# A two-layer chunked attention: the key mask on GpSimd, layer 1's sums and statistics a period later

## The chip, the cores and the metric

The kernel runs on one core of a Trainium2 chip. The metric is the device time of one execution in microseconds (us); lower is better. Five engines work side by side, each with its own instruction queue: PE (TensorE, matmuls), DVE (VectorE), ACT (ScalarE), POOL (GpSimd) and SP (SyncE), which only issues transfers here. They wait for one another by semaphores.

## The reference, cut to what matters

Two layers of the same form are applied to x (16 x 256 x 2048). Both take queries, keys and values from the same context tensor, so the layers' attention parts don't depend on each other; only the residual sums and the normalisations do.

```python
def layer(x, ctx, masks, W_in, b_in, W_out, b_out):
    q, k, v = split(ctx.transpose(0, 2, 1) @ W_in.T + b_in)      # 256 channels, 8 heads of 32
    # chunks of 64 time steps: qh, kh, vh are [batch, chunk, 64, head, 32]
    scores = einsum('bnqhd,bnkhd->bnhqk', qh, kh) / sqrt(32)
    scores = scores + where(masks > 0, 0.0, -1e9)                # by key
    attn = softmax(scores, axis=-1)
    out = einsum('bnhqk,bnkhd->bnqhd', attn, vh) @ W_out.T + b_out
    out = out.transpose(0, 2, 1) * masks + x
    mu, var = mean(out, axis=2), mean((out - mu)**2, axis=2)     # over all 2048 time steps
    return (out - mu) * rsqrt(var + 1e-5)
x = layer0(x, ctx, ...); x = layer1(x, ctx, ...)
```

## The kernel before, in words

The 16 batches are cut into 64 blocks of 512 time steps, four to a batch. One **period** i of the software pipeline handles block i in two **units**, u = 2i (layer 0, l=0) and u = 2i+1 (layer 1, l=1). The order on each engine is written out by hand, and engines meet only through semaphores. The names `L...` are line numbers of the kernel before.

- **PE** (`pe_unit`, L445) does in each unit: the second attention product of unit u-2 (`attend`, L440), the scores of unit u (`score`, L422), the projections of q and k of unit u+1 (`fill_qk`), the projection of its v in two halves (`fill_v`), and the output projection of unit u-2 (`fill_out`). All projections are matmuls of line L328; a product in float32 is made of three passes over a high and a low part (`ctx_hi`, `ctx_lo`). The second half of v waits until ACT has stored q (L517), since both use one bank. `score` waits until DVE has taken the last output projection out of its banks (`w_taken`).
- **DVE** (`dve_block`, L726) does in each unit: the transpose of the probabilities of unit u-1 (L676), twice mask-and-maximum (L662, L670), the low part of the attended values (`o_lo`, L652), twice sum and reciprocal (L680, L684), and `take_out` (L691), which takes the output projection of unit u-2 out of PSUM in two instructions. In l=1 it also makes the key mask `key_neg` of the next block (`make_key_neg`, L637, two instructions), the statistics of layer 0 (`statistics(0, ...)`, L706, ahead of `take_out`) and those of layer 1 for a block four blocks back (`statistics(1, ...)`, at the unit's end). After the last block of a batch `aggregate` (L713 to L721) turns the batch's statistics into mean and variance.
- **POOL** (`pool_block`, L903) subtracts the maximum (`shift`, L866, twice), multiplies by the reciprocal (`divide`, L871, twice), splits the next context block (`ctx_lo`, L861, end of l=0), adds x (`add_x`, L881, start of l=1) and adds layer 1's output to the normalised layer 0 (`add_residual`, L887, end of l=1). `inverse_std` (L896, L900) follows `aggregate` once a batch.
- **ACT** (`act_unit`, L554) moves v, the attended values (`o_hi`), k and q out of PSUM, takes the exponentials (L530), splits `ctx_hi` (L504), and normalises in place with two instructions a block (L547): layer 0's in l=1, layer 1's in l=0, each between q and k or q and the second exponential.
- **SP** issues the transfers in its own order: eight small ones that finish the transpose (`softT`), x, the next key mask, the store of a finished block (`store_out`, which waits for `norm1_done`), the masks and the next context block. Results sit in a ring of eight blocks (`res`); `add_x` of a block waits until the block eight earlier is stored (`out_stored`).

Statistics need whole batches, so block r's layer-0 normalisation comes four periods after its sum (`LAG`), and its layer-1 normalisation eight.

Of the kernel before, what the change touches and what calls it, by code (L numbers as in the profile page):

```python
# [30 lines left out]
P = 128  # L31
# [23 lines left out]
def build_attention(nc, x, ctx_in, mask, w_in_t, b_in, w_out_t, b_out, out):  # L55
# [9 lines left out]
    with ExitStack() as es:  # L65
# [110 lines left out]
        dve_waited, pe_waited = sem("dve_waited"), sem("pe_waited")  # L176
# [148 lines left out]
        def _(pe):  # L325
# [48 lines left out]
            def fill_qk(u, l, m, bank):  # L374
# [6 lines left out]
                project(l, 1 - bank, m, bank, (k_filled, q_filled)[bank])  # L381
# [63 lines left out]
            def pe_unit(i, l):  # L445
# [53 lines left out]
        def _(act):  # L499
# [54 lines left out]
            def act_unit(i, l, n=None, norm0=False, norm1=False):  # L554
                def normalise_meanwhile(m):
                    if l == 0 and norm1:
                        normalise(1, i - 1 - RES_RING, n - 1, m, norm1_done)
# [16 lines left out]
                if l == 0 and exists(i + 1, BLOCKS):  # L574
                    split_ctx_hi(i + 1)

# [56 lines left out]
        def _(dve):  # L633
            def make_key_neg(i):
                dve.wait_ge(keymask_loaded, 32 * (i + 1))
                for s in range(SIDES):
                    nc.vector.tensor_scalar(key_neg[:, s],  # L637
                                            key_mask[:, :, s * SQ:(s + 1) * SQ]
                                            .rearrange("p (f c) k -> p f c k", f=HALVES).unsqueeze(3)
                                            .to_broadcast([P, HALVES, HALF_PAIRS, KT, SQ]),  # L640
                                            0.0, NEG, ALU.is_le, ALU.mult).then_inc(key_neg_ready, 1)

# [14 lines left out]
            def mask_scores(u, l, hf):  # L657
                dve.wait_ge(scores_filled, u + 1)

# [66 lines left out]
            def dve_block(i, b=None, norm0=False, norm1=False, layers=range(LAYERS)):  # L726
                r = i - 1
                before = b is not None
                for l in layers:
# [6 lines left out]
                    if l == 1 and exists(i + 1, BLOCKS):  # L736

                        make_key_neg(i + 1)
# [7 lines left out]
                    if l == 1 and before:  # L746
                        dve.wait_ge(x_added, r + 1)
                        statistics(0, r, b)
                    if before:
                        if l == 1 and norm1:  # L750
# [6 lines left out]
                    if l == 1 and norm0:  # L757
# [215 lines left out]
```

## Time and profile before

| | |
|---|---|
| median of 3 runs | 2299.39 us (2297.49 to 2303.96) |
| the profiled execution | 2294.45 us |
| its span, first to last instruction | 2292.6 us |
| PE busy | 1991.0 us (87%) |
| DVE busy | 1927.1 us (84%) |
| POOL busy | 1443.3 us (63%) |
| ACT busy | 1127.4 us (49%) |
| mean granted clock of PE | 0.936 of full speed |

Span and busy times are of one profiled execution. A busy share is an average over the run; which engine sets the length of a period is read from a timeline of one period, where each row is one instruction (or a merged group), and the bracket at its end gives the idle time of the engine ahead of it and what ended it. A row of the view by windows gives each engine's busy time in a stretch, then PEclk, the share of full clock that PE was granted. Rows that say "issue" name no releaser.

### The profile page before, as it was taken

To read this page: it belongs to the slowest core of one execution; us is meant where nothing else is said; L and a number is where in the kernel's file an instruction comes from. 1 tells how busy PE (TensorE), PEld (TensorE's weight loads), DVE (VectorE), ACT (ScalarE), POOL (GpSimd) and SP (SyncE) were. 2 spreads that over 40 slices of the span, in tenths; PEclk is the share of its full clock that TensorE was granted. 3 is DMA by queue.
4 is the path that set the end of the run, shared out by engine and by line. 5 is a ranking of instruction groups with operands and counts; after the bars stand their busy time and mean duration, and the time that the engine had idled before them with its cause. 6 is when DMAs were issued, how large, how long until landed. Compare 5 with 4: busy or idle time off the path is not lost.

```text
span 2292.6 us, 95386 instructions
## 1 busy us (share of the span) xinstructions
PE 1991.0 (87%) x40460; PEld 1689.0 (74%) x40460; DVE 1927.1 (84%) x2198; ACT 1127.4 (49%) x1596; POOL 1443.3 (63%) x744
## 2 busy tenths in 40 slices
PE   8999888898888988889889889898898988988983
PEld 7887777777777777777777777777777777777772
DVE  6998888888888888888888888788888888888886
ACT  4445455445454454555544454454545554545443
POOL 4666666566566665665666666666666566666664
PEclk9999999999998999999999999998999989999996
DMA  4545345454454454545545455444554545444534
GB/s 123 127 122 124 93 124 136 109 133 111 119 140 109 124 127 115 135 107 127 138 109 124 118 126 133 103 124 122 123 133 108 126 128 118 124 123 122 133 97 139
DMA packets 156873, 279.35 MB, mean 122 GB/s; under 512 B 57008, under 2 KB 58288, under 8 KB 156848
## 3 DMA queue, kind: packets, MB, share of 16 engines
q1 hardware_dynamic: 156848, 279.02, 49.0%
q8 instruction: 15, 0.25, 0.0%
q14 instruction: 10, 0.08, 0.0%
HBM read 111.16 MB, written 33.55 MB: 63 GB/s over the span
## 4 chain that ended last, share of the span: by engine, by line
PE 29%; issue 27%; DVE 22%; POOL 17%; ACT 2%; POOLq 1%; DVEq 1%; SPq 0%; DMA 0%; ACTq 0%
PE proj L328 11%; PE scores L328 10%; DVE soft L662 7%; POOL res L887 6%; DVE key_neg L637 6%; POOL soft L871 5%; POOL soft L866 5%; PE scores L422 5%; PE att L440 4%; DVE o_lo L652 4%; DVE total L680 3%; ACT q L517 2%; DVE inv_total L684 1%; POOL rstd L896 1%; DVE stats L706 1%
## 5 line engine op out<-in xcount | busy, mean ns | idle before, releaser
L866 POOL TENSOR_TENSOR soft<-soft,top 128x1024 f32<-128x1024 f32 x256 | 490.6, 1916 | 524.6 <-DVE top L670 524.5
L871 POOL TENSOR_TENSOR soft<-soft,inv_total 128x1024 f32<-128x1024 f32 x256 | 486.3, 1915 | 239.1 <-DVE inv_total L684 239.0
L524 ACT ACTIVATE v<-proj 128x512 f32<-128x512 f32 x256 | 139.1, 595 | 560.8 <-PE att L440 559.3
L328 PE MATMUL proj<-w_in_lo,ctx_hi 128*128 128x256 f32 x1024 | 235.5, 315 | 190.3 <-ACT q L517 182.8
L530 ACT ACTIVATE soft<-soft 128x1024 f32<-128x1024 f32 x256 | 269.9, 1054 | 219.2 <-POOL soft L866 216.4
L328 PEld LDWEIGHTS proj<-w_in_lo,ctx_hi 128*128 128x128 f32 x1024 | 183.7, 211 | 218.5 <-ACT q L517 195.1
L328 PE MATMUL proj<-ctx_hi,w_in_lo 128*128 128x512 f32 x1022 | 335.9, 410 | 5.2 <-POOL ctx_lo L861 4.3
L680 DVE TENSOR_REDUCE total<-soft 128x16 f32<-128x1024 f32 x256 | 306.9, 1199 | 27.2 <-ACT soft L530 27.2
L328 PE MATMUL proj<-ctx_hi,w_in_hi 128*128 128x512 f32 x1022 | 321.7, 396 | 0.0
L328 PE MATMUL proj<-ctx_lo,w_in_hi 128*128 128x512 f32 x1022 | 321.0, 395 | 0.0
L670 DVE TENSOR_REDUCE top<-soft 128x16 f32<-128x1024 f32 x256 | 312.4, 1220 | 8.8
L662 DVE TENSOR_TENSOR soft<-scores,key_neg 128x1024 f32<-128x1024 f32 x256 | 309.7, 1210 | 10.6 <-PE scores L422 8.3
L676 DVE STREAM_TRANSPOSE soft<-soft 128x2048 f32<-128x2048 f32 x128 | 294.5, 2301 | 9.6 <-issue 4.9
L706 DVE BATCH_NORM_STATS2 stats<-res (+1 forms) x256 | 164.3, 684 | 143.0 <-POOL res L887 141.3
L510 ACT ACTIVATE k<-proj,bias_in 128x512 f32<-128x512 f32 x256 | 176.2, 688 | 185.8 <-PE proj L328 183.3
L422 PE MATMUL scores<-k,q 32*64 32x64 f32 x16384 | 204.3, 232 | 51.6 <-DVE att L691 42.6
L422 PEld LDWEIGHTS scores<-k,q 32*64 32x64 f32 x16384 | 189.7, 130 | 69.0 <-issue 61.8
L440 PEld LDWEIGHTS att<-softT,v 64*32 64x32 f32 x16384 | 171.1, 106 | 79.1 <-issue 79.0
L328 PE MATMUL proj<-w_in_hi,ctx_hi 128*128 128x256 f32 x1024 | 228.4, 308 | 0.0
L328 PE MATMUL proj<-w_in_hi,ctx_lo 128*128 128x256 f32 x1024 | 227.5, 307 | 0.0
L328 PEld LDWEIGHTS proj<-ctx_lo,w_in_hi 128*128 128x128 f32 x1022 | 193.5, 189 | 45.5
L328 PEld LDWEIGHTS proj<-ctx_hi,w_in_hi 128*128 128x128 f32 x1022 | 193.1, 189 | 44.7
(75 smaller groups left out, 3293.4 us busy)
## 6 DMA issues: line engine op xcount, KB each, us to landing
softT<-soft SPq DMA_DIRECT2D x1024, 128.0 KB, 2.4
mask<-mask_dram SPq DMA_DIRECT2D x128, 256.0 KB, 3.4
x_raw<-x_dram SPq DMA_DIRECT2D x64, 512.0 KB, 6.4
out_dram<-res SPq DMA_DIRECT2D x64, 512.0 KB, 2.7
ctx_raw<-ctx_dram SPq DMA_DIRECT2D x63, 512.0 KB, 6.6
key_mask<-mask_dram SPq DMA_DIRECT2D x128, 64.0 KB, 4.1
res<-w_in_t_dram SPq DMA_DIRECT2D x3, 256.0 KB, 5.6
res<-w_in_t_dram SPq DMA_DIRECT2D x1, 768.0 KB, 6.8
```

The lines of the kernel that those rows point to most:

```text
L328: mm = nc.tensor.matmul(dst, w, m, start=(j == 0), stop=(j == len(products) - 1))
L422: mm = nc.tensor.matmul(scored[c * CHUNK:(c + 1) * CHUNK, rt, :, p // HALF_PAIRS, (p % HALF_PAIRS) * KT + g, :], q_sb[rows, g, tok], k_sb[ ...
L440: mm = nc.tensor.matmul(att[d, c, col:col + CHUNK], v_sb[l][keys, p, g, d], softT[keys, :, p // HALF_PAIRS, rt, p % HALF_PAIRS, g, :], sta ...
L510: nc.scalar.activation(k_sb[:, m, :], proj[:, 0, :], ACT.Identity, bias=bias_in[:, l, KT + m:KT + m + 1]).then_inc(k_stored, 1)
L530: nc.scalar.activation(half_of(soft[l], hf), half_of(soft[l], hf), ACT.Exp).then_inc(exp_done, 1)
L662: nc.vector.tensor_tensor(soft[l][:, :, hf].rearrange("p s r c g k -> p s r (c g k)"), scored[:, :, :, hf].rearrange("p r s x k -> p s r ( ...
L670: nc.vector.reduce_max(top[:, l, hf, :], per_softmax(soft[l], hf), AX.XY).then_inc(topped, 1)
L676: nc.vector.transpose(flat, flat).then_inc(transposed, 1)
L680: nc.vector.reduce_sum(total[:, l, hf, :], per_softmax(soft[l], hf), AX.XY).then_inc(totalled, 1)
L706: nc.vector.bn_stats(stats[l][:, m, b, :], res[:, i % RES_RING, m, :]).then_inc(stats_done, 1)
L866: nc.gpsimd.tensor_tensor(by_side(soft[l], hf), by_side(soft[l], hf), per_key(top[:, l, hf, :]), ALU.subtract).then_inc(shifted, 1)
L871: nc.gpsimd.tensor_tensor(by_side(soft[l], hf), by_side(soft[l], hf), per_key(inv_total[:, l, hf, :]), ALU.mult).then_inc(divided, 1)
```

## The change

**GpSimd makes the key mask.** `make_key_neg` moves from DVE to POOL, between `shift` and `divide` of l=1; DVE's `mask_scores` waits for it. The function waits for the masks' last readers (`masked`) before it writes.

**Layer 1 is added, measured and aggregated a period later.** POOL issues `add_residual` at the start of l=0, with the index lowered by one, in place of the end of l=1. DVE's `statistics(1, ...)` moves from the end of l=1 to l=0, between the reciprocals and `take_out`. `aggregate` moves from between two periods into l=0 of the next batch's first period, behind those statistics, and `inverse_std` stands there between POOL's two `divide`.

**ScalarE normalises layer 1 at the end of l=0**, behind `ctx_hi`, instead of among k, q and the exponentials.

**PE's first projection of a fresh context block** does its four passes with `ctx_hi` ahead of the wait for `ctx_lo`, where it waited for both before the first.

```diff
-            def project(l, what, m, bank, filled):
+            def project(l, what, m, bank, filled, fresh=None):
                 cols = slice((what * KT + m) * P, (what * KT + m + 1) * P)
+                if fresh is not None:
+                    pe.wait_ge(ctx_hi_ready, fresh + 1)
+                    for k in range(KT):
+                        for j, w in enumerate((w_in_lo[l], w_in_hi[l])):
+                            nc.tensor.matmul(proj[:, bank, :], w[:, k, cols], ctx_hi[:, k, :],
+                                             start=(k == 0 and j == 0), stop=False)
+                    pe.wait_ge(ctx_lo_ready, fresh + 1)
+                    for k in range(KT):
+                        mm = nc.tensor.matmul(proj[:, bank, :], w_in_hi[l][:, k, cols], ctx_lo[:, k, :],
+                                              start=False, stop=(k == KT - 1))
+                    mm.then_inc(filled, 1)
+                    return
...
-                if l == 1:
-
-                    pe.wait_ge(ctx_lo_ready, i + 2)
                 for m in range(KT):
                     for bank in range(2):
-                        fill_qk(u + 1, 1 - l, m, bank)
+
+                        fill_qk(u + 1, 1 - l, m, bank, i + 1 if l == 1 and m == 0 and bank == 0 else None)
...
-                    if l == 0 and norm1:
-                        normalise(1, i - 1 - RES_RING, n - 1, m, norm1_done)
...
                 if l == 0 and exists(i + 1, BLOCKS):
                     split_ctx_hi(i + 1)
+                if l == 0 and norm1:
+                    for m in range(KT):
+                        normalise(1, i - 1 - RES_RING, n - 1, m, norm1_done)
...
             def mask_scores(u, l, hf):
                 dve.wait_ge(scores_filled, u + 1)
+                dve.wait_ge(key_neg_ready, SIDES * ((u - l) // 2 + 1) if isinstance(u, int) else u - l + SIDES)
...
-                    if l == 1 and exists(i + 1, BLOCKS):
-
-                        make_key_neg(i + 1)
...
+                    if l == 0 and added is not None:
+                        dve.wait_ge(res1_added, r - LAG)
+                        statistics(1, r - LAG - 1, added)
+                    if l == 0 and after is not None:
+                        after()
...
-                    if l == 1 and norm0:
-                        dve.wait_ge(res1_added, r - LAG + 1)
-                        statistics(1, r - LAG, b)
...
+            def make_key_neg(i):
+                pool.wait_ge(keymask_loaded, 32 * (i + 1))
+
+                reached(pool, masked, 4 * i)
+                pool.sem_inc(pool_waited)
+                for s in range(SIDES):
+                    nc.gpsimd.tensor_scalar(key_neg[:, s],
...
-            def pool_block(i, before=True, norm0=False, norm1=False):
+
+            def pool_block(i, before=True, added=False, recycled=False, after=None):
                 for l in range(LAYERS):
                     u = 2 * i + l
                     if l == 1 and before:
-                        add_x(i - 1, recycled=norm1)
+                        add_x(i - 1, recycled)
+                    if l == 0 and added:
+                        add_residual(i - 2 - LAG)
                     for hf in range(HALVES):
                         shift(u, l, hf)
-                    for hf in range(HALVES):
-                        divide(u, l, hf)
-                    if l == 1 and norm0:
-                        add_residual(i - 1 - LAG)
+                    if l == 1 and exists(i + 1, BLOCKS):
+                        make_key_neg(i + 1)
+                    divide(u, l, 0)
+                    if l == 0 and after is not None:
+                        after()
+                    divide(u, l, 1)
                     if l == 0 and exists(i + 1, BLOCKS):
                         split_ctx_lo(i + 1)
```

DVE, from the reciprocals of l=0 to the end of l=1 in the loop over a batch's blocks, before (lines of the kernel before; `att` is layer 1's output, `top` the maxima, `total` the sums):

```order
191 L684 RECIPROCAL inv_total<-total 128x16
194 L691 SCALAR_TENSOR_TENSOR masked_out<-scores,bias_out,mask 128x512
196 L691 SCALAR_TENSOR_TENSOR masked_out<-scores,bias_out,mask 128x512
197 L676 STREAM_TRANSPOSE soft<-soft 128x2048
...
206 L637 TENSOR_SCALAR key_neg<-key_mask 128x256 x2
...
216 L706 BN_STATS stats<-res 128x6
220 L691 SCALAR_TENSOR_TENSOR att<-scores,bias_out,mask 128x512
223 L691 SCALAR_TENSOR_TENSOR att<-scores,bias_out,mask 128x512
226 L706 BN_STATS stats<-res 128x6
228 L706 BN_STATS stats<-res 128x6
```

The same stretch after the change, with its own line numbers:

```order
342 L688 RECIPROCAL inv_total<-total 128x16
345 L710 BN_STATS stats<-res 128x6
347 L710 BN_STATS stats<-res 128x6
350 L695 SCALAR_TENSOR_TENSOR masked_out<-scores,bias_out,mask 128x512
352 L695 SCALAR_TENSOR_TENSOR masked_out<-scores,bias_out,mask 128x512
353 L680 STREAM_TRANSPOSE soft<-soft 128x2048
```

The key mask is gone from DVE, and the second pair of statistics stands ahead of `masked_out` in l=0 and no longer at the end of l=1.

POOL, one whole period in the loop over a batch's blocks, before:

```order
63 L866 TENSOR_TENSOR soft<-soft,top 128x2x512
65 L866 TENSOR_TENSOR soft<-soft,top 128x2x512
66 L871 TENSOR_TENSOR soft<-soft,inv_total 128x2x512 x2
68 L861 TENSOR_TENSOR ctx_lo<-ctx_raw,ctx_hi 128x1024
73 L881 TENSOR_TENSOR res<-masked_out,x_raw 128x1024
75 L866 TENSOR_TENSOR soft<-soft,top 128x2x512
77 L866 TENSOR_TENSOR soft<-soft,top 128x2x512
78 L871 TENSOR_TENSOR soft<-soft,inv_total 128x2x512 x2
82 L887 TENSOR_TENSOR res<-res,att 128x1024
```

And after:

```order
145 L903 TENSOR_TENSOR res<-res,att 128x1024
148 L882 TENSOR_TENSOR soft<-soft,top 128x2x512
150 L887 TENSOR_TENSOR soft<-soft,inv_total 128x2x512 x2
152 L877 TENSOR_TENSOR ctx_lo<-ctx_raw,ctx_hi 128x1024
157 L897 TENSOR_TENSOR res<-masked_out,x_raw 128x1024
159 L882 TENSOR_TENSOR soft<-soft,top 128x2x512
161 L882 TENSOR_TENSOR soft<-soft,top 128x2x512
164 L869 TENSOR_SCALAR key_neg<-key_mask 128x256 x2
165 L887 TENSOR_TENSOR soft<-soft,inv_total 128x2x512 x2
```

The addition into `res` stands between the same two neighbours of the cycle (the last `divide` of l=1 and the first `shift` of l=0), and the two instructions of the key mask are new between `shift` and `divide` of l=1.

In the first period of a batch the aggregation now stands inside l=0. On POOL:

```order
120 L882 TENSOR_TENSOR soft<-soft,top 128x2x512
121 L887 TENSOR_TENSOR soft<-soft,inv_total 128x2x512
123 L912 TENSOR_TENSOR rstd<-var_eps,minus_half 128x4
124 L916 TENSOR_TENSOR neg_mean_rstd<-neg_mean,rstd 128x4
125 L887 TENSOR_TENSOR soft<-soft,inv_total 128x2x512
```

Before, `rstd` and `neg_mean_rstd` stood behind the addition into `res`, ahead of the next period's first `shift`.

## Rows read from the trace of the kernel before

**Rows 1.** The waits of the whole run: us in total, times, longest.

```profile
PE proj L328 <- ACT q L517: 182.8, 58, 3.9
DVE stats L706 <- POOL res L887: 141.3, 59, 2.5
DVE masked_out L691 <- PE scores L328: 131.9, 122, 2.2
```

**Rows 2.** DVE's first transposes at period 5's and at period 62's layer-1 unit.

```profile
182.00 2.31 DVE L676 STREAM_TRANSPOSE soft<-soft 128x2048 f32<-128x2048 f32 x1
...
2199.66 2.30 DVE L676 STREAM_TRANSPOSE soft<-soft 128x2048 f32<-128x2048 f32 x1
```

**Rows 3.** DVE's timeline over one ordinary period.

```profile
1048.97 2.29 DVE L676 STREAM_TRANSPOSE soft<-soft 128x2048 f32<-128x2048 f32 x1
...
1060.38 0.25 DVE L684 RECIPROCAL inv_total<-total 128x16 f32<-128x16 f32 x1
1062.00 0.75 DVE L691 SCALAR_TENSOR_TENSOR masked_out<-scores,bias_out,mask 128x512 f32<-128x512 f32 x1 [1.36 <-PE scores L328]
...
1064.07 2.30 DVE L676 STREAM_TRANSPOSE soft<-soft 128x2048 f32<-128x2048 f32 x1
...
1071.19 2.23 DVE L637 TENSOR_SCALAR key_neg<-key_mask 128x256 f32<-128x256 f32 x2
...
1078.74 1.39 DVE L691 SCALAR_TENSOR_TENSOR att<-scores,bias_out,mask 128x512 f32 x2
1082.55 1.29 DVE L706 BATCH_NORM_STATS2 stats<-res  x2 [2.41 <-POOL res L887]
1083.75 2.30 DVE L676 STREAM_TRANSPOSE soft<-soft 128x2048 f32<-128x2048 f32 x1
```

**Rows 4.** PE's timeline in the same period: the second half of v.

```profile
1057.34 0.56 PE L328 MATMUL proj<-w_in_lo,ctx_hi 128*128 128x256 f32 x2 [3.03 <-ACT q L517]
```

**Rows 5.** View by windows: PE, PEld, DVE, ACT, POOL busy, PEclk, DMA share, GB/s.

```profile
122.00:152.00 30.00, 29.11 (x672) 24.92 (x660) 28.53 (x32) 14.85 (x21) 20.17 (x11) 1.00 0.51 127
...
1049.00:1083.70 34.70, 30.77 (x633) 26.21 (x632) 29.55 (x33) 17.56 (x26) 22.27 (x11) 0.95 0.52 125
```

**Rows 6.** PE's clock behind the wait of rows 4: window, PE busy, PEclk, DMA, GB/s.

```profile
1057.30:1060.70 3.40, 3.36 (x15) 0.55 0.46 167
```

**Rows 7.** Timelines of an early period, before layer 1 is added: DVE, then PE.

```profile
108.09 2.31 DVE L676 STREAM_TRANSPOSE soft<-soft 128x2048 f32<-128x2048 f32 x1
...
137.90 2.31 DVE L676 STREAM_TRANSPOSE soft<-soft 128x2048 f32<-128x2048 f32 x1
...
108.22 1.58 PE L422 MATMUL scores<-k,q 32*64 32x64 f32 x128 [0.73 <-DVE att L691]
138.01 1.58 PE L422 MATMUL scores<-k,q 32*64 32x64 f32 x128 [0.85 <-DVE att L691]
```

**Rows 8.** POOL's timeline in layer 1's unit of the ordinary period.

```profile
1071.35 1.92 POOL L866 TENSOR_TENSOR soft<-soft,top 128x1024 f32<-128x1024 f32 x1 [0.47 <-DVE top L670]
1076.22 3.79 POOL L871 TENSOR_TENSOR soft<-soft,inv_total 128x1024 f32<-128x1024 f32 x2 [2.96 <-DVE inv_total L684]
```

**Rows 9.** Prices: key mask (min/median/max ns), then groups (busy us, mean ns | idle).

```profile
L637 DVE TENSOR_SCALAR key_neg<-key_mask x128: 281/288/2036, 17.0 to 2207.0; 128x256 f32<-128x256 f32 x128
...
L530 ACT ACTIVATE soft<-soft 128x1024 f32<-128x1024 f32 x256 | 269.9, 1054 | 219.2 <-POOL soft L866 216.4
...
L920 POOL TENSOR_TENSOR ctx_lo<-ctx_raw,ctx_hi 128x512 fp32r<-128x512 f32 x2 | 2.5, 1273 | 5.8 <-ACT ctx_hi L583 5.8
...
L896 POOL TENSOR_TENSOR rstd<-var_eps,minus_half 128x4 f32<-128x4 f32 (+1 forms) x18 | 17.1, 948 | 59.3 <-DVE var_eps L721 59.3
```

**Rows 10.** A batch's end: DVE's last statistics, and POOL's second small operation behind the aggregation.

```profile
1153.10 1.29 DVE L706 BATCH_NORM_STATS2 stats<-res  x2 [2.42 <-POOL res L887]
...
1156.92 0.20 POOL L900 TENSOR_TENSOR neg_mean_rstd<-neg_mean,rstd 128x4 f32<-128x4 f32 x1
```

**Rows 11.** The stores of finished blocks, issue to landing.

```profile
DMA to landing us min/median/max: 2.7/2.7/4.7
```

More of the change, by code:

```diff
@@ L371, in project_values, with fill_qk @@
                            v_filled if j == 1 else None)
-            def fill_qk(u, l, m, bank):
+            def fill_qk(u, l, m, bank, fresh=None):
                 if m == 0:
@@ L380, in fill_qk @@
                     pe.wait_ge((k_stored, q_stored)[bank], 2 * u + 1)
[L381 removed]
+                project(l, 1 - bank, m, bank, (k_filled, q_filled)[bank], fresh)
             def fill_v(u, l, half):
@@ L722, in aggregate, with dve_block @@
                 v.then_inc(var_ready, 1)
-            def dve_block(i, b=None, norm0=False, norm1=False, layers=range(LAYERS)):
+            def dve_block(i, b=None, added=None, recycled=False, after=None, layers=range(LAYERS)):
                 r = i - 1
@@ L783, in _ @@
                 nc.vector.tensor_tensor(lo[:], raw, hi[:].bitcast(f32), ALU.subtract).then_inc(w_lo_ready, 1)
-            make_key_neg(0)
-            dve.wait_ge(key_neg_ready, SIDES)
             NB = BLOCKS_PER_BATCH
-            for i in range(2):
-                dve_block(i, i - 1 if i > 0 else None)
+            dve_block(0)
+            dve_block(1, 0)
             with dve.Fori(2, NB + 1) as i:
                 dve_block(i, dve.snap(i - 1))
-            aggregate(0, [0], 2 * NB)
-            with dve.Fori(0, NB) as b:
-                dve_block(b + NB + 1, b, norm0=True)
-            aggregate(1, [0, 1], 6 * NB)
-            with dve.Fori(2, BATCH - 1) as n:
-                with dve.Fori(0, NB) as b:
-                    dve_block(dve.snap(n * NB + b + 1), b, norm0=True, norm1=True)
-                aggregate(n, [0, 1], (4 * n + 2) * NB)
+            dve_block(NB + 1, 0, after=lambda: aggregate(0, [0], 2 * NB))
+            with dve.Fori(1, NB) as b:
+                dve_block(b + NB + 1, b, added=dve.snap(b - 1))
+            dve_block(2 * NB + 1, 0, added=NB - 1, recycled=True, after=lambda: aggregate(1, [0, 1], 6 * NB))
+            with dve.Fori(1, NB) as b:
+                dve_block(b + 2 * NB + 1, b, added=dve.snap(b - 1), recycled=True)
+            with dve.Fori(3, BATCH - 1) as n:
+                dve_block(dve.snap(n * NB + 1), 0, added=NB - 1, recycled=True,
+                          after=lambda: aggregate(n - 1, [0, 1], (4 * n - 2) * NB))
+                with dve.Fori(1, NB) as b:
+                    dve_block(dve.snap(n * NB + b + 1), b, added=dve.snap(b - 1), recycled=True)
             n = BATCH - 1
-            with dve.Fori(0, NB - 2) as b:
-                dve_block(b + n * NB + 1, b, norm0=True, norm1=True)
+            dve_block(n * NB + 1, 0, added=NB - 1, recycled=True,
+                      after=lambda: aggregate(n - 1, [0, 1], (4 * n - 2) * NB))
+            with dve.Fori(1, NB - 2) as b:
+                dve_block(b + n * NB + 1, b, added=dve.snap(b - 1), recycled=True)
             last, u = BLOCKS - 1, UNITS - 1
-            dve_block(last, NB - 2, norm0=True, norm1=True, layers=[0])
+            dve_block(last, NB - 2, added=NB - 3, recycled=True, layers=[0])
             transpose_soft(u - 1, 0)
```

51 lines of the change are left out of this document (26 added, 25 removed).

## The prediction

> **What bounds the kernel now.** I read the busy shares first (PE 87%, DVE 84%: neither is full, so waits count), then the waits. The largest on the two busy engines are PE on ACT for q, 182.8 us in 58 waits, DVE on POOL's addition into `res`, 141.3 us in 59, and DVE on PE's output projection, 131.9 us in 122 [rows 1]: the first two come once a period, the last twice. From period 5 to period 62 there are 57 periods in 2199.66 - 182.00 = 2017.7 us, or 35.40 us each [rows 2]; an ordinary one takes 34.8 us and the ones at a batch's end are longer.
>
> The period has a cause that the reader can see in DVE's timeline [rows 3]. Let T0 be the start of the transpose in l=0 (1048.97) and T1 that in l=1 (1064.07). DVE waits 1.36 us for PE ahead of `masked_out`, spends 2.23 us on the two key masks, and behind `att` stands still 2.41 us until POOL has added block i-5, to measure it. Meanwhile PE started on the scores as soon as `att` was taken (1080.1), so PE runs ahead of the softmax by the wait and the statistics, and pays later: its second half of v waits 3.03 us for q, which ACT stores only behind an exponential that DVE's maxima release [rows 4]. Behind that wait PE was granted 0.55 of full clock in the next 3.4 us, almost the 1.2 GHz level of the two (1.2 and 2.4) [rows 6], and its late output makes DVE's 1.36 us. So one bubble on DVE comes back as one on PE.
>
> The trace holds a natural experiment. In the early periods nothing is added for layer 1. There a period takes 137.90 - 108.09 = 29.8 us [rows 7] with PEclk 1.00, against 0.95 later [rows 5], though DVE still makes the key mask.
>
> **The change, part by part.**
>
> 1. Key mask off DVE. It takes its 2.23 us out of DVE's chain, nearly 2.2 from start to start. One of the pair takes 0.29 us and the other up to 2.04 [rows 9]; its slow one runs beside POOL's second `shift` [rows 3, 8]. Gain 2.2.
> 2. Statistics of layer 1 later. POOL's addition keeps its place in the cycle (only the loop's cut moves), but its reader now comes some 10 us later. The wait of 2.4 is gone from the end of l=1, and the statistics (1.2 from start to start) stand ahead of `masked_out`, where DVE waited 1.36 [rows 3]. Gain 2.4 + 1.2.
> 3. What becomes late next. DVE's wait for PE in l=0 was 1.36, and another 0.65 between the two `masked_out` (1062.00 + 0.75 to 1063.40): 2.0. Of this the statistics fill 1.2; the remaining 0.8 goes, since PE starts its scores with T0 now and no longer waits for q. Against it, in l=1 the key mask had covered the second exponential: POOL's second `shift` ends at 1073.27, T1 + 9.2 [rows 8], a normalisation of layer 0 may stand ahead, and the exponential takes 1.05 [rows 9], so its sum can start at about T1 + 10.5. DVE without the mask would be there at T1 + 9.7: `att` begins at T1 + 14.7, less the statistics (1.2), a sum and a reciprocal (about 1.5, an estimate) and the mask's 2.2. Cost 0.8. The two cancel.
>
> DVE's period: 34.8 - 2.2 - 2.4 - 1.2 - 0.8 + 0.8 = 29.0. PE's own period, without any wait, is 138.01 - 108.22 - 0.85 = 28.94 [rows 7], and that is a floor which this change doesn't touch. Both say 29.0. It is also what the early period gives: 29.8 less 2.2 for the mask, plus 1.2 for the statistics, plus waits of the size above. The split of the fresh projection moves two matmuls of six behind the other four: no work more, and four matmuls of room for `ctx_lo`. None of the large waits is for it [rows 1]. Gain 0.
>
> 4. Key mask on POOL. The trace has no TENSOR_SCALAR on POOL. Bounds from the nearest rows: POOL's 4-element product takes 0.20 us [rows 10], its `shift` over four times as many elements 1.92 [rows 8]. A 512-element subtraction takes 1.27 [rows 9]; half of that and a little fixed cost is 0.7, an estimate that I take: 1.4 for the pair. POOL is idle 2.96 there now [rows 8], but DVE comes to the reciprocal 2.2 sooner, so only 0.8 is left. What counts: `shift` ends at T1 + 9.2, the pair at T1 + 10.6, the two `divide` (3.79) at T1 + 14.4, and DVE wants to transpose at T1 + 14.6 (10.5 + 1.5 + 1.2 + 1.4). Hidden with 0.2 to spare, and PE's floor adds a little: I take 1.7 for the pair as the limit, and each us above it is paid in each of 62 periods.
>    [...]
>    By the rows POOL is busy 22.27 of 34.70 [rows 5], so I let the pair cost nothing beyond the margin.
> 5. Layer 1's normalisation at the end of ACT's l=0. ACT is idle there until PE has attended, so its two instructions are covered. But the block's store, and by the ring `add_x` eight blocks on, follow it. Behind the second exponential (T0 + 10.3, by the pace of l=1) stand `ctx_hi` and the two normalisations, together some 2.7 at no more than the exponential's 1.05 each: T0 + 13.0. With the landing of 2.7 [rows 11] the slot is free at T0 + 15.7, or T1 + 1.4. Before its first `shift` of l=1, at 1071.35 - 0.47 - 1.92 = 1068.96 or T1 + 4.9 [rows 8], POOL needs 2.4 for `add_x` (twice the 512-element price of rows 9), so it may start at T1 + 2.5. In time: 0.
> 6. Batch's end. Before, aggregation stood between periods. From the start of the last statistics to POOL's second small operation it is 1156.92 + 0.20 - 1153.10 = 4.0 us [rows 10]. Now this stands between POOL's two `divide` of l=0. DVE's last reciprocal begins at 1060.38, T0 + 11.4 [rows 3], the statistics at T0 + 11.7, so POOL is free at T0 + 15.7 and its second `divide` ends at T0 + 17.7, where DVE would transpose at T0 + 14.3 (11.7 + 1.2 + 1.4). What queues behind on POOL: `ctx_lo` and `add_x`. PE gets `ctx_lo` at T1 + 2.4 and waits in pieces of about 1 us. Cost 3.4 us, 14 times between periods 5 and 62.
>
> **The sum.** Span 2292.6 - 2017.7 + 57 x 29.0 + 14 x 3.4 = 1975.5. The last layer-1 unit ahead of the tail saves 19.7 - 14.7, of which the statistics moved behind it take back 1.2: -3.8. Periods 1 to 4 save about 0.8 each and the first aggregation costs 3.4: 0. The tail keeps its work. Span 1971.7. The profiled execution's own time is 1.85 above its span, and the median of the runs 4.94 above that execution: **1978 us**, 14% less.
>
> **Rivals.**
> - *POOL's key mask is dear.* At the price of a whole `shift`, 1.92 each, the pair takes 3.84, the transpose starts at T1 + 16.8 in place of 14.7: 2.1 x 62 = 130, giving 2108 us. Against: a quarter of the elements and one input.
> - *The store arrives late.* If the block's store lands after 4.7 [rows 11] in place of 2.7, the slot is free at T1 + 3.4, `add_x` ends at T1 + 5.8, and `shift`, wanted at T1 + 4.9, starts 0.9 late: in 53 periods 48 us, 2026 us. For: the transfers share one queue; against: the median is the minimum. A wait of 1 us anywhere else in every period would give 2040.
> - *The clock stays low.* If PE still waits 3 us once a period, 0.45 of 3.4 us is lost each time, 1.5 [rows 4, 6], and the period is above 31: some 57 x 2.1 = 120 more, 2098. Against: the early periods [rows 5, 7].
> - *Slower.* POOL's `pow` takes 948 ns for 4 elements [rows 9], 237 ns each. Should compare-and-multiply run element by element like it, at even a tenth, a mask costs 6.1 us, the pair 12.2, and each period grows by 12.2 - 1.7 = 10.5: 1978 + 62 x 10.5 = 2629. It decides from 5.2 + 1.7 = 6.9 us a pair (321 us / 62 = 5.2), 3.5 us each. For: an unseen operation; against: POOL's rows with 512 elements or more lie at 1.9 to 2.5 ns an element [rows 8, 9].
> - *The gain is only the mask's*, if something else holds the period at 34.8 - 2.2: 62 x 2.2 = 136, 2163. Against: rows 7.
>
> **Chances.** Forecast (1945 to 2010) 0.70; late store or another 1 us a period 0.10; dear mask 0.08; low clock 0.05; only the mask 0.04; slower 0.03. The low end, 1945, is a batch's end at 1.5 in place of 3.4 (-27), with the price of 0.20 for the mask changing nothing, since PE's floor holds. The high end, 2065, is 1.4 us more in each of 62 periods (87): the late store, a wait elsewhere, or two thirds of the dear mask. Faster by more than 0.3%, about what a measurement here can tell from no change: 0.96; same 0.01; slower 0.03.
>
> **What would show it.** Right: ordinary periods near 29.0; DVE without a wait on `res`; PE without a wait for q and PEclk at 1.00; key mask on POOL below 0.85 us each and `divide` following; a period about 3.4 longer once in four, with POOL waiting for `var_eps` between two `divide`. Wrong: DVE's transpose waiting for POOL in every l=1 (step 4), POOL's `shift` late behind `add_x` (step 5), PE idle near 3 us (step 3).

## The result and the profile after

The changed kernel takes **2035.64 us** (median of 4 runs, 2034.08 to 2037.91) against 2299.82 us for the kernel before on the same chip: a ratio of 0.885 (95% interval 0.8835 to 0.8866), or 264 us less. The forecast was 1978 us in a range of 1945 to 2065, so the direction and the range held, the narrower forecast (1945 to 2010, with a chance of 0.70) did not, and 1978 was 58 us too low. The profiled execution took 2034.08 us, its span is 2032.3 us, and PE was granted 0.981 of full clock on the mean (0.936 before).

The busy shares of the changed kernel and the releasers of its waits (us in total, times, longest):

```profile
PE 1884.7 (93%) x40460; PEld 1601.3 (79%) x40460; DVE 1794.9 (88%) x2070; ACT 1127.8 (55%) x1596; POOL 1576.3 (78%) x872
```

```profile
DVE soft L680 <- POOL soft L887: 58.6, 78, 2.4
POOL res L897 <- DMA out_dram<-res: 58.0, 54, 1.4
POOL rstd L912 <- DVE var_eps L725: 56.2, 18, 9.1
...
PE att L453 <- DMA softT<-soft: 48.3, 37, 4.3
DVE soft L666 <- PE scores L435: 43.4, 35, 3.2
...
PE proj L328 <- ACT q L528: 10.2, 13, 0.9
PE proj L342 <- POOL ctx_lo L877: 10.0, 14, 0.8
```

The wait of PE for q fell from 182.8 us to 10.2, and DVE's wait for POOL's addition into `res` (141.3) is gone [rows 1]. In their place stand three waits that [rows 1] did not have: DVE's transpose for POOL's `divide`, POOL's `add_x` for a store, and PE's attention product for the eight `softT` transfers (20.6 us before, 48.3 now).

DVE's transposes of the same two layer-1 units as in [rows 2], in its timeline:

```profile
183.29 2.31 DVE L680 STREAM_TRANSPOSE soft<-soft 128x2048 f32<-128x2048 f32 x1 [1.17 <-POOL soft L887]
...
1941.60 2.30 DVE L680 STREAM_TRANSPOSE soft<-soft 128x2048 f32<-128x2048 f32 x1
```

57 periods take 1758.3 us, 30.85 each (35.40 before). Over the run, by the place of the period in its batch (from one layer-1 transpose to the next): 33.12 us for a batch's first, then 30.73, 29.82 and 29.73 (before 36.93, 34.84, 34.68, 35.18). The best lie mostly at 29.24, the shortest at 29.09. The forecast had 29.0 for three and 32.4 for the first, 1700.6 us in all. So 57.7 us of what was missed lie in the periods, and 3 in the start and the tail.

One l=1 unit of an ordinary period, first DVE and then POOL and SP's queue. T1 = 1083.04 is the start of its transpose:

```profile
1093.56 1.22 DVE L684 TENSOR_REDUCE total<-soft 128x16 f32<-128x1024 f32 x1 [0.72 <-ACT soft L541]
1094.82 0.25 DVE L688 RECIPROCAL inv_total<-total 128x16 f32<-128x16 f32 x1
1095.09 1.29 DVE L710 BATCH_NORM_STATS2 stats<-res  x2
1096.29 1.40 DVE L695 SCALAR_TENSOR_TENSOR att<-scores,bias_out,mask 128x512 f32 x2
1097.96 2.31 DVE L680 STREAM_TRANSPOSE soft<-soft 128x2048 f32<-128x2048 f32 x1 [0.27 <-POOL soft L887]
```

```profile
1085.92 2.42 POOL L897 TENSOR_TENSOR res<-masked_out,x_raw 128x1024 f32 x1 [1.19 <-DMA out_dram<-res]
1088.28 3.82 POOL L882 TENSOR_TENSOR soft<-soft,top 128x1024 f32<-128x1024 f32 x2
1092.06 2.11 POOL L869 TENSOR_SCALAR key_neg<-key_mask 128x256 f32<-128x256 f32 x2
1094.13 3.80 POOL L887 TENSOR_TENSOR soft<-soft,inv_total 128x1024 f32<-128x1024 f32 x2
```

```profile
1082.37 0.41 SPq L241 DMA_DIRECT2D out_dram<-res  x1
1083.34 1.14 SPq L237 DMA_DIRECT2D mask<-mask_dram  x2
1085.08 0.38 SPq L229 DMA_DIRECT2D ctx_raw<-ctx_dram  x1
1085.91 4.99 SPq L252 DMA_DIRECT2D softT<-soft  x8
```

On POOL these rows form a chain without a gap from the store to DVE's transpose: `add_x` waits 1.19 us for the store, `shift`, the key mask and `divide` follow back to back, and the transpose waits 0.27 for them. The key mask takes 2.11 us, where 1.4 was the estimate and 1.7 the limit. SP's queue shows what stands ahead of `softT`: a store, then two masks and a context block, 1.5 MB in all. The windows of the same unit (busy us of each engine and instructions, PEclk, share of the 16 transfer engines, GB/s), and the eight `softT` of that unit with their landing in us:

```profile
1087.00:1089.00 2.00, 2.00 (x10) 1.61 (x10) 1.97 (x3) 1.29 (x3) 2.00 (x2) 1.00 1.00 323
1089.00:1091.00 2.00, 2.00 (x12) 1.65 (x11) 2.00 (x3) 2.00 (x3) 2.00 (x2) 1.00 1.09 223
1091.00:1093.00 2.00, 2.00 (x19) 2.00 (x18) 1.81 (x3) 2.00 (x4) 2.00 (x2) 1.00 1.04 220
1093.00:1095.00 2.00, 2.00 (x13) 1.76 (x12) 1.40 (x2) 0.53 (x1) 2.00 (x3) 1.00 1.01 224
1095.00:1097.00 2.00, 1.59 (x7) 0.94 (x5) 1.98 (x5) 0.00 (x0) 2.00 (x2) 1.00 0.46 130
```

```profile
softT<-soft SPq DMA_DIRECT2D x8, 128.0 KB, 4.7
```

For 8 us the transfer engines are full, and PE loses 0.41 us in the window in which they empty. In l=0 of the kernel before, with no load just ahead, a `softT` lands in 2.3; for the l=0 unit of this period the trace of the changed kernel gives no landing.

The batch's end in the changed kernel, on POOL, then DVE's next transpose, then PE's attention product of the unit that follows:

```profile
1289.89 1.92 POOL L887 TENSOR_TENSOR soft<-soft,inv_total 128x1024 f32<-128x1024 f32 x1 [0.81 <-DVE inv_total L688]
1294.47 1.03 POOL L912 TENSOR_TENSOR rstd<-var_eps,minus_half 128x4 f32<-128x4 f32 x1 [2.66 <-DVE var_eps L725]
1295.58 0.20 POOL L916 TENSOR_TENSOR neg_mean_rstd<-neg_mean,rstd 128x4 f32<-128x4 f32 x1
1295.73 1.91 POOL L887 TENSOR_TENSOR soft<-soft,inv_total 128x1024 f32<-128x1024 f32 x1
```

```profile
1297.68 2.31 DVE L680 STREAM_TRANSPOSE soft<-soft 128x2048 f32<-128x2048 f32 x1 [2.00 <-POOL soft L887]
```

```profile
1313.66 1.63 PE L453 MATMUL att<-softT,v 64*32 64x64 f32 x109 [2.04 <-DMA softT<-soft]
```

POOL waits 2.66 us between the two `divide`, DVE then 2.00 for the second, and PE 2.04 for `softT` one unit on.

### The profile page after: what moved, and what is told of

It is laid out like the page before. It is cut to its first block, busy times and chain, and to the rows that moved or that the text cites. A ratio compares the mean times of both kernels' runs of the same rounds, so it can differ in the third digit from the quotient of the medians.

```text
span 2032.3 us, 95195 instructions
## 1 busy us (share of the span) xinstructions
PE 1884.7 (93%) x40460; PEld 1601.3 (79%) x40460; DVE 1794.9 (88%) x2070; ACT 1127.8 (55%) x1596; POOL 1576.3 (78%) x872
## 4 chain that ended last, share of the span: by engine, by line
PE 40%; DVE 13%; DMA 13%; issue 12%; POOL 11%; SPq 9%; ACT 2%; DVEq 0%; POOLq 0%; ACTq 0%
PE proj L328 18%; DMA softT<-soft 12%; SPq L252 7%; PE scores L435 7%; PE scores L328 7%; PE att L453 6%; DVE soft L666 5%; POOL ctx_lo L877 4%; POOL soft L887 3%; DVE total L684 2%; POOL soft L882 2%; DVE o_lo L655 2%; PE proj L338 1%; DVE top L674 1%; SPq L229 1%
## 5 line engine op out<-in xcount | busy, mean ns | idle before, releaser
L684 DVE TENSOR_REDUCE total<-soft 128x16 f32<-128x1024 f32 x256 | 311.2, 1216 | 76.8 <-ACT soft L541 76.8
L680 DVE STREAM_TRANSPOSE soft<-soft 128x2048 f32<-128x2048 f32 x128 | 295.3, 2307 | 58.6 <-POOL soft L887 58.6
L328 PE MATMUL proj<-ctx_hi,w_in_lo 128*128 128x512 f32 x898 | 291.2, 405 | 4.4 <-POOL ctx_lo L877 3.7
L328 PE MATMUL proj<-ctx_hi,w_in_hi 128*128 128x512 f32 x898 | 283.3, 397 | 0.0
L328 PE MATMUL proj<-ctx_lo,w_in_hi 128*128 128x512 f32 x898 | 282.6, 396 | 0.0
L453 PE MATMUL att<-softT,v 64*32 64x64 f32 x16384 | 194.1, 230 | 59.1 <-DMA softT<-soft 48.3
L558 ACT ACTIVATE res<-res,neg_mean_rstd,rstd (+1 forms) x250 | 194.1, 804 | 67.3 <-POOL neg_mean_rstd L916 67.3
L435 PEld LDWEIGHTS scores<-k,q 32*64 32x64 f32 x16384 | 192.8, 133 | 48.3 <-issue 43.9
L528 ACT ACTIVATE q<-proj,bias_q 128x512 f32<-128x512 f32 x256 | 174.5, 682 | 94.2 <-PE proj L328 94.2
L328 PE MATMUL proj<-w_in_lo,ctx_hi 128*128 128x256 f32 x1024 | 206.6, 283 | 10.3 <-ACT q L528 10.2
L328 PE MATMUL proj<-w_in_hi,ctx_lo 128*128 128x256 f32 x1024 | 206.0, 283 | 0.0
L328 PE MATMUL proj<-w_in_hi,ctx_hi 128*128 128x256 f32 x1024 | 205.5, 282 | 0.0
L328 PEld LDWEIGHTS proj<-ctx_lo,w_in_hi 128*128 128x128 f32 x898 | 170.1, 189 | 40.4
```

Source lines behind the costliest of these rows:

```text
L328: mm = nc.tensor.matmul(dst, w, m, start=(j == 0), stop=(j == len(products) - 1))
L435: mm = nc.tensor.matmul(scored[c * CHUNK:(c + 1) * CHUNK, rt, :, p // HALF_PAIRS, (p % HALF_PAIRS) * KT + g, :], q_sb[rows, g, tok], k_sb[ ...
L453: mm = nc.tensor.matmul(att[d, c, col:col + CHUNK], v_sb[l][keys, p, g, d], softT[keys, :, p // HALF_PAIRS, rt, p % HALF_PAIRS, g, :], sta ...
L558: a = nc.scalar.activation(res[:, i % RES_RING, m, :], res[:, i % RES_RING, m, :], ACT.Identity, bias=neg_mean_rstd[:, l, m:m + 1], scale= ...
L680: nc.vector.transpose(flat, flat).then_inc(transposed, 1)
L684: nc.vector.reduce_sum(total[:, l, hf, :], per_softmax(soft[l], hf), AX.XY).then_inc(totalled, 1)
```

## The experiments

Every kernel ran beside the kernel before on its chip. Its ratio is to that; differences to the changed kernel are differences of medians to 2035.64. "Places" are the mean lengths of a batch's first, second, third and last period. Each expectation names the theories that it sets against one another; the suspects were the late store (step 5), the dear mask (step 4) and the transfers of l=1.

**1. Layer 1 normalised early, except in a batch's first period.**

```diff
 def normalise_meanwhile(m):
+    if l == 0 and norm1 and not late:
+        normalise(1, i - 1 - RES_RING, n - 1, m, norm1_done)
...
-if l == 0 and norm1:
+if l == 0 and norm1 and late:
```

> The changed kernel, with ScalarE's two normalisations of layer 1 back at their old place (between q and k, and between q and the second exponential) in every period but a batch's first, where they have to follow the aggregation. SyncE can then issue the store some 4 us earlier. Theory L (late store: the block's store now stands right ahead of the masks, the context block and the eight small transfers of softT, and they land late): the wait of GpSimd's add_x on the store (58 us in 54 waits) goes, softT lands again in about 2.4 to 3.5 us (median 4.9 now), PE's waits for softT (48 us) fall below 25, and the time falls from 2036 to 2000 to 2015. Rival P (GpSimd is the pace, by its dearer key mask of 1.07 us each): within 5 us of 2036. Rival D (the transfers are simply denser in a shorter period): add_x's wait goes, worth at most 15 us, and softT keeps landing in 4.9.

Measured: 2031.54 us (2020.08 to 2035.64), ratio 0.8822 (0.8785 to 0.8859); places 33.05, 31.01, 29.57, 29.46. `add_x` waited 16.6 us for stores instead of 58.0, and yet only 4 us came back, which the two intervals don't separate from none. PE still waited 39.7 us for `softT`, where theory L had less than 25. A wait of POOL that is seen in 54 units is not 54 times its length on the clock. The late store as the main cause falls.

**2. The key mask back on DVE,** at its old place; all else as changed.

```diff
 # dve_block, l=1
+if l == 1 and exists(i + 1, BLOCKS):
+    make_key_neg(i + 1)
...
 # pool_block, l=1
-if l == 1 and exists(i + 1, BLOCKS):
-    make_key_neg(i + 1)
```

> The changed kernel with the key mask back on VectorE, behind the maxima of layer 1's unit; all else as changed. Theory: VectorE's chain grows by the mask's 2.2 us, less the 0.7 it waits now for the second exponential and the 0.3 it waits for the division: about 1.1 us in each of 62 periods, 2036 + 70 = 2105, some of it taken back where PE's waits for softT hid behind it (2085 to 2105). Rival P (the mask on GpSimd costs what it saves): 2036 or less.

Measured: 2068.02 us, ratio 0.8987 (0.8962 to 0.9012); the best periods mostly at 30.18, places 33.47, 31.16, 30.38, 30.61. Less than expected: beside the other parts of the change, the mask's place is worth 32 us, though its 2.2 us are gone from DVE in each of 62 periods (136 us). Either place has a cost: with the mask on DVE its wait for the exponential is 27.5 us in place of 76.8, and that for `divide` 33.5 in place of 58.6, so part of the mask's time was time that DVE waited anyway.

**3. The key mask on POOL alone,** in the kernel before (the edit of 2 the other way round, and DVE's wait on `key_neg_ready` moved into `mask_scores`).

> The kernel before with only the key mask moved to GpSimd, between shift and divide of layer 1's unit. Taken alone the prediction priced this at 2163 (2.2 us in 62 periods), which holds if VectorE's own chain sets layer 1's unit. Theory now: VectorE still waits at the unit's end for GpSimd's addition, and GpSimd's chain behind its second shift (mask 2.1, two divisions 3.8, addition 2.4) ends only 0.8 us earlier than before (T1 + 17.5 in place of T1 + 18.3), so the gain is 0.8 x 62 = 50 and the time 2250.

Measured: 2222.82 us, ratio 0.9662 (0.9639 to 0.9684), places 36.36, 33.88, 33.18, 33.19: 27 us less than was expected. DVE's waits for the addition into `res` grew (141.3 us before), and those for the second exponential grew more (27.2 before):

```profile
DVE stats L698 <- POOL res L884: 160.6, 59, 2.9
...
DVE total L672 <- ACT soft L530: 76.1, 143, 4.1
```

The mask alone gives 77 us. The other parts without it give 2299.8 - 2068.0 = 232. Together they give 264, not 309, so the two overlap.

**4. A small store:** an eighth of each block's columns is stored and the rest of the output is left unwritten.

```diff
-sp.dma_start(at(out_blocks, i), res[:, i % RES_RING])
+sp.dma_start(at(out_blocks, i)[:, :, 0:64], res[:, i % RES_RING][:, :, 0:64])
```

> The changed kernel, storing only the first 64 of each block's 512 columns: the rest of the output is left out. Order and waits are the same; only the store's traffic shrinks to an eighth (64 KB in place of 512). Theory L by traffic: softT's landing falls from 4.9 towards 2.4 to 3.5 us, PE's waits for softT from 48 to below 20 us, add_x's wait on the store shrinks, and the time falls to 2000 to 2015. Rival P (GpSimd is the pace): within 5 us of 2036 except for what add_x waited. Rival D (density of all transfers; the store is 33 of 279 MB): under 10 us.

Measured: 2022.79 us, ratio 0.879 (0.8759 to 0.882), places 33.12, 30.40, 29.74, 29.69. `add_x` waits for no store any more; PE still waits for `softT`, 54.0 us in 41 waits. So the store is worth some 13 us, by bytes and by lateness together.

**5. No split of the fresh projection:** PE waits for `ctx_lo` ahead of its first q and k projections.

```diff
 score(u)
+if l == 1:
+    pe.wait_ge(ctx_lo_ready, i + 2)
...
-        fill_qk(u + 1, 1 - l, m, bank, i + 1 if l == 1 and m == 0 and bank == 0 else None)
+        fill_qk(u + 1, 1 - l, m, bank)
```

> The changed kernel without the split of the fresh projection: PE waits for ctx_lo before the first of its six passes, as before the change. In an ordinary period ctx_lo is ready about 0.2 us before PE comes to it, so nothing changes there; at a batch's end, where ctx_lo is late, the four passes over ctx_hi (0.9 us) no longer fill the wait: 14 x 0.9 = 13, so 2036 to 2050. Rival: the split also carries ordinary periods, and without it each loses some tenths: above 2055.

Measured: 2040.81 us, ratio 0.8858 (0.8834 to 0.8882). PE waits for `ctx_lo` 43.0 us in 16 waits, up to 3.8, about one for each batch's end, and the granted clock is 0.970 on the mean in place of 0.981. The split is worth 5 us by the medians and 2 by the ratios, which the intervals don't separate from none; "gain 0" was close.

**6. SP's order of transfers.** In the unit l=1 the context block, layer 0's mask and the key mask are issued behind the eight `softT`; in the unit l=0 layer 1's mask, x and the store are issued behind theirs. Nothing is left out, and no other engine's order changes. The new order in `sp_block`, for the loop's periods (waits and the lines taken out not shown; `move_softT(2 * r, 0)` runs in the unit l=1):

```diff
+move_softT(2 * r, 0)
+load_ctx(r + 2)
+load_mask(0, r)
+load_key_mask(r + 2)
+move_softT(2 * r + 1, 1)
+load_mask(1, r)
+sp.dma_start(x_raw[:], at(x_blocks, r)).then_inc(x_loaded, 16)
+store_out(r - RES_RING, norm1_done, r - RES_RING + 1)
```

> The changed kernel with another order on SyncE. Now mask and context block are issued right ahead of layer 1's unit's eight softT transfers, and x right behind them, and from T1 + 3 to T1 + 14 the transfer engines are about 100% busy. New order: in layer 1's unit softT first, then the context block, one mask and the key mask; in layer 0's unit softT, the other mask, x, the store. The same transfers, the same bytes. Theory Q (the transfers bunched into layer 1's unit end last there, and PE waits for softT or comes late to the attention product; after a batch's end, where PE is ahead, most): PE's waits for softT fall from 48 to below 10 us, ordinary periods from 29.7 to 30.7 on average to the 29.24 of the best, and the time to 1995 to 2008. Rival B (the period behind a batch's end is long because of the batch's end itself): above 2025.

Measured: **1992.15 us** (1991.18 to 1993.72), ratio 0.8648 (0.8634 to 0.8663), places 32.53, 29.65, 29.24, 29.24: a batch's last two periods now take what only the best took. SP's queue, the landing times of this run, and windows of an l=1 unit whose transpose starts at 1085.39, at about the same distance from it as those above:

```profile
1084.15 0.41 SPq L241 DMA_DIRECT2D out_dram<-res  x1
1087.72 4.97 SPq L252 DMA_DIRECT2D softT<-soft  x8
1093.14 0.39 SPq L229 DMA_DIRECT2D ctx_raw<-ctx_dram  x1
```

```profile
softT<-soft SPq DMA_DIRECT2D x1024, 128.0 KB, 2.3
mask<-mask_dram SPq DMA_DIRECT2D x128, 256.0 KB, 3.9
```

```profile
1089.40:1091.40 2.00, 2.00 (x10) 1.63 (x9) 1.97 (x3) 1.30 (x3) 1.77 (x2) 1.00 0.88 201
1091.40:1093.40 2.00, 2.00 (x12) 1.71 (x11) 2.00 (x3) 2.00 (x4) 1.53 (x2) 1.00 0.89 205
1093.40:1095.40 2.00, 2.00 (x19) 2.00 (x18) 1.74 (x3) 2.00 (x3) 2.00 (x2) 1.00 0.74 210
1095.40:1097.40 2.00, 2.00 (x12) 1.69 (x11) 1.78 (x3) 0.14 (x1) 2.00 (x3) 1.00 0.79 240
```

`softT` lands in 2.3 in both units (4.7 in the l=1 unit shown of the changed kernel), the transfer engines are no longer full, and PE's wait for it is gone from the loop. That is 43.5 us of time, 39.4 of it in the 57 periods. The store is still issued 3.6 us ahead of `softT`, as before (1082.37 and 1085.91); what no longer stands between them is two masks and a context block, 1 MB. Which of these matters was not tried one by one. The Trainium skill (DMA: Bandwidth & Descriptors, "Queues, rings and completion order") says that each transfer engine takes the descriptors of one issuing engine's ring in order; by that a `softT` issued right behind 1 MB waits for it. The traces agree: the same eight transfers land in 4.7 behind it and in 2.3 without it.

**7. The aggregation behind both `divide`.**

```diff
 divide(u, l, 0)
+divide(u, l, 1)
 if l == 0 and after is not None:
     after()
-divide(u, l, 1)
```

> The changed kernel with GpSimd's inverse_std (once a batch) behind the second division of layer 0's unit in place of between the two. Theory (the batch's end costs what the second division waits): VectorE transposes at T0 + 15.6 in place of T0 + 17.7, ctx_lo ends at T0 + 18.1 in place of T0 + 20.1, so the first period of a batch falls from 33.1 to about 31.1 us: 14 x 2.0 = 28, 2008. Rival: PE, which is ahead there by those 2 us, was waiting for softT in the next period anyway, so part is given back: 2015 to 2030 with the first period at 31.1 and the second longer.

Measured: 2035.38 us, ratio 0.8831 (0.8816 to 0.8846), places 31.04, 33.15, 29.87, 29.91. The first period is 2.1 shorter and the second 2.4 longer: all given back, as the rival had it. The wait for `softT` grew by 4 us (52.4), the wait for the store by 28 (86.2 us, longest 3.3), which points to the store. Run 9 takes the wait for `softT` out.

**8. The key mask behind the second `divide`.**

```diff
-if l == 1 and exists(i + 1, BLOCKS):
-    make_key_neg(i + 1)
 divide(u, l, 0)
 ...
 divide(u, l, 1)
+if l == 1 and exists(i + 1, BLOCKS):
+    make_key_neg(i + 1)
```

> The changed kernel with GpSimd's key mask behind the two divisions of layer 1's unit in place of ahead of them. Theory (the pair costs 2.1 us against 1.7 that were free, so the transpose waits about 0.3 us in every layer-0 unit): VectorE's waits on the division fall from 59 us to below 40, and the time by 5 to 20 us. Rival P (GpSimd as a whole is the pace): no change, since its work is the same; a new wait of VectorE's mask_scores for the key mask, or of GpSimd's first shift, takes the place: 2030 to 2045.

Measured: 2023.51 us (2016.17 to 2033.33), ratio 0.8791 (0.8755 to 0.8826); the best periods at 28.92 but for one of 28.25, DVE's wait for `divide` 33.2 us in 17 waits in place of 58.6 in 78. The dear mask is real, and small.

**9. Runs 6 and 7 together** (what moves is GpSimd's `inverse_std`, which the text below calls ScalarE's statistics).

> The changed kernel with SyncE's order of the run e6_sp_order and ScalarE's statistics behind both divides as in e7_std_behind. Theory Q (the transfers before the softT transfer held the periods back): the 2.1 us that e7_std_behind won in a batch's first period and lost in the second through later softT transfers are now kept, since no matmul waits for softT: 14 x 2.0 = 28 us under e6_sp_order's 1992, so about 1964 us; a batch's first period 30.5, its second 29.7. Rival B (what the second period gave back in e7 was VectorE's own backlog or GpSimd's, not the transfer): first period 30.5, second 31.5 to 32, and the time stays at 1985 to 1995.

Measured: 1988.9 us (1987.8 to 1991.7), ratio 0.8637 (0.8619 to 0.8655), places 30.44, 31.57, 29.24, 29.24. Theory Q's forecast of 1964 falls; the rival's holds. PE no longer waits for `softT`, and still the second period takes back 1.9 of the 2.1. POOL's timeline of a batch's end shows a chain that would do it:

```profile
1383.35 1.03 POOL L914 TENSOR_TENSOR rstd<-var_eps,minus_half 128x4 f32<-128x4 f32 x1 [0.75 <-DVE var_eps L727]
1384.46 0.20 POOL L918 TENSOR_TENSOR neg_mean_rstd<-neg_mean,rstd 128x4 f32<-128x4 f32 x1
1384.61 2.38 POOL L879 TENSOR_TENSOR ctx_lo<-ctx_raw,ctx_hi 128x1024 fp32r<-128x1024 f32 x1
1389.85 2.43 POOL L899 TENSOR_TENSOR res<-masked_out,x_raw 128x1024 f32 x1 [2.86 <-DMA out_dram<-res]
```

POOL is free at 1386.99 but needs the slot of the block eight back. That block's normalisation can only start when `neg_mean_rstd` is there (1384.66), takes 1.52 on ACT, and its store, issued at 1386.86, lands at 1389.85. Whatever POOL does between, this chain is as long, and `shift` stands behind `add_x`, the exponential behind `shift`, and DVE's sum behind that:

```profile
1395.28 1.22 DVE L686 TENSOR_REDUCE total<-soft 128x16 f32<-128x1024 f32 x1 [2.44 <-ACT soft L543]
```

Over the whole run DVE waits 94.2 us for the exponential, 66.5 in run 6: 28 more, what 14 x 2.0 would be. The chain is read from the trace and not shown by an experiment. A longer ring of results would cut it; that was not tried on the chip, so its worth stays open.

**10. Runs 6 and 8 together.**

> The changed kernel with SyncE's order of e6_sp_order and the key mask made behind GpSimd's second divide as in e8_mask_behind. If the mask's 2.1 us ahead of the divides is the last 0.3 to 0.6 us of each period once softT is out of the way (the wait of VectorE's transpose for GpSimd's divide): 57 x 0.3 = 17 us less, 1975 us, the ordinary period 28.9. If the periods of e6_sp_order already stand on VectorE's own work: 1988 to 1995, nothing gained.

Measured: **1973.2 us** (1970.85 to 1976.7), ratio 0.8564 (0.8547 to 0.8581), places 32.25, 29.11, 29.00, 28.99. It is the fastest of all, 62 us under the changed kernel. The window of an ordinary period, and the waits of the whole run:

```profile
1092.87:1121.87 29.00, 28.89 (x654) 24.73 (x641) 27.44 (x31) 17.65 (x25) 24.47 (x14) 1.00 0.56 149
```

```profile
DVE soft L682 <- POOL soft L889: 33.2, 17, 2.4
...
PE scores L437 <- DVE masked_out L697: 12.6, 14, 1.0
```

PE is busy 28.89 of 29.00 us at full granted clock. That is the floor of 28.94 that the prediction read from the early period [rows 7]. The 33.2 us that are left between DVE and `divide` come in 17 waits, about one for each batch's end.

**11. All three moves.**

> The changed kernel with all three moves: SyncE's order, statistics behind both divides, key mask behind the second divide. If their gains add: 1992 - 28 - 17 = 1947 us. If they are paid out of the same slack (VectorE's own work becomes the floor at about 28.9 a period): 1955 to 1975. If GpSimd's mask, now late, holds VectorE's masked_out of the next period: over 1980.

Measured: 1976.25 us (1973.45 to 1977.96), ratio 0.8579 (0.8561 to 0.8597), places 30.16, 31.14, 28.98, 28.99; not told from run 10. The aggregation's place changes nothing here either, since the store of run 9 is what binds (`add_x` waited 2.9 at most, 86.4 us in all).

**12. The kernel before with SP's order of run 6.**

> Control: the kernel before, with SyncE's order of e6_sp_order and nothing else. Theory Q says that the order of transfers binds only since the change made VectorE and GpSimd quicker; in the kernel before, TensorE waited for softT only 20.6 us in all: at most that is won, 2280 to 2305 us. Rival: the order is good by itself, whatever the kernel, and takes 40 us or more: 2260 or less.

Measured: 2299.88 us, ratio 0.9994 (0.9979 to 1.0009). PE's wait for `softT` fell from 20.6 us to

```profile
PE att L442 <- DMA softT<-soft: 4.2, 1, 4.2
```

and nothing came of it. This order of the transfers is worth something only in the changed kernel.

## Why the prediction was right, and where it missed

**Right.** The bubble of the kernel before was read rightly: with the statistics and the addition a period later, DVE no longer waits for `res`, PE in the ordinary period no longer for q, and PEclk is 1.00 there. Steps 1 to 3 give a period of 29.0 and PE a floor of 28.94; the changed kernel's best lie at 29.24, and run 10's, with both faults out of the way, at 28.99 to 29.00. There the same 57 periods take 1699.9 us where the sum has 1700.6. Step 3's cost of 0.8 for the second exponential is 0.72 in the unit shown.

**What held with luck.** The measured time lies in the range and outside the part that had 0.70, and the range's low end does not come out of its own terms: 1978 less 27 is 1951, not 1945. Two of the three signs of being wrong appeared, both small: DVE's transpose waits for POOL in the l=1 unit (0.27 us), and `add_x` is late. The key mask took 1.07 us each, above the 0.85 that was named as right.

**The term that was missing: the transfers of l=1,** 39.4 us of the 57.7 (57 periods take 1758.3 us in the changed kernel and 1718.9 in run 6). The prediction said of stalls what is late next, and listed DVE, ACT and POOL; it costed the transfer queue only for the store's own landing (step 5). Yet the trace before showed it. Its transfers in the l=1 unit of [rows 3], 1066 to 1072 us, and PE's attention product behind them:

```profile
softT<-soft SPq DMA_DIRECT2D x8, 128.0 KB, 5.1
```

```profile
1078.20 1.47 PE L440 MATMUL att<-softT,v 64*32 64x64 f32 x128 [0.29 <-DMA softT<-soft]
```

In l=0 the landing was 2.3. PE came to the attention product late enough to wait only 0.29 us. With the period 5.6 us shorter the same 8 us of full transfer engines stand where PE is early, and the unit behind a batch's aggregation, where DVE is 2.00 us late, pays the most (2.04 us in the PE row above). The rival "a wait of 1 us anywhere else in every period", 2040 us, comes nearest; it named no place and shared 0.10 with the late store. That its number fits is in part luck: 39.4 us of transfers and 19.0 of the mask (below) are 0.69 and 0.33 us a period.

**Step 4, the dear mask:** the pair measured 2.11 us against an estimate of 1.4 and a stated limit of 1.7. Above that limit the step charged each us in full, (2.11 - 1.7) x 57 = 23 us; moving the mask out of the way gave 19.0 (runs 6 to 10, 1718.9 to 1699.9) and 12 without the better order (run 8). The mechanism and its limit were near right, the price was mis-sized: it was scaled from a 512-element two-input row, 2.5 ns an element, and measured 1070 ns for 256, 4.2 ns each. The pair's 2.11 is still no more than the 2.23 that it takes on DVE beside POOL's `shift` [rows 3].
The Trainium skill (GPSIMD Engine Reference, section 4.1) puts elementwise work on VectorE and calls GpSimd about twice as slow for two inputs and roughly at line rate for one. The mask has one input, and the trace disagrees with the second: 1.07 us on POOL, where the faster one of a pair takes 0.29 on DVE.

**Step 5, "in time: 0"** failed as a statement about the trace, since `add_x` waited 54 times for a store, 1.19 us in the unit shown. As a term it was near right: taking the lateness away gave 4 us (run 1), taking most of the bytes away too gave 13 (run 4).

**Step 6, the batch's end:** 3.4 us forecast. Measured over the ordinary period, 3.88 over 29.24 in the changed kernel and 3.25 over 29.00 in run 10. The size held, and so did the path: POOL waits for `var_eps` between its two `divide`. But with that removed (runs 7, 9, 11) the next period becomes longer, by the trace for the store of the block eight back, which step 6 did not see.

**Rivals.** The clock did not stay low, and the mask is nothing like `pow`, so neither the slow clock's case nor the slower one came. The mask's gain was not the limit of the whole. By itself it is less than that rival had: run 3 gives 2222.82 us, not 2163. The rival forgot what step 3 had: without the mask DVE comes early to its sum, and its wait for the exponential grew by 49 us (0.8 x 62 = 50). It waited for `res` 19 us more, and 18 less for PE's output projection: 50 of the 60 us.

## What to carry to other kernels

When a change takes a stall out of a period, ask of every transfer too whether it will still be in time: read its landing by unit and not by its median, look at what the same queue has issued ahead of it, and put the transfer that somebody waits for ahead of the loads that are wanted a period later. In this case that cost nothing and gave 43 us, and it gave nothing in the kernel before, where other waits held the period. A wait that the trace shows has to be tried before it is priced: 41 of the 58 us that POOL waited for stores were worth about 4, 43 of the 48 us that PE waited for `softT` were worth 43, and removing the wait between two `divide` gave nothing, since the next period took it back.

## What the runs showed of the hardware

- A compare-and-multiply of 128x256 f32 on POOL takes 1.06 to 1.07 us, more per element (4.2 ns) than a two-input operation over 1024 (1.9 ns). Instructions of the same shape on DVE took 0.28 to 2.04 us in the kernel before, and averaged 1.14.
- The bytes moved say little on how full the transfer engines are: in windows with a transfer share of 1.00 to 1.09 only 220 to 224 GB/s moved from 1089 us on, while `softT` was landing, and 323 in the window ahead, in which none of them had landed.
- Without the wait for q, PE was granted 1.00 of full clock (2.4 GHz) in an ordinary period, against 0.95 with a wait of 3 us in it [rows 4, 5].
